# Recurrent stage: the halves of a tile run half a turn apart, and banks are waited for per gate

**Profile.** One profiled execution on the slowest core, in us unless ns is written; L12 is line 12 of the kernel. 1 busy time (PEld: TensorE's weight loads), 2 busy tenths in 40 slices (PEclk: granted clock), 3 DMA queues, 4 the chain that ended last, 5 costly groups with the idle time before them and its releaser, 6 DMA issues. The chain is left out here.

```text
span 889.7 us, 12620 instructions
## 1 busy us (share of the span) xinstructions
PE 772.6 (87%) x4589; PEld 648.3 (73%) x4589; DVE 549.2 (62%) x1304; ACT 446.6 (50%) x784; POOL 233.7 (26%) x459
## 2 busy tenths in 40 slices
PE   2998988898999999678867699898779999999994
PEld 1898756677888787455522577687769999899993
DVE  4466797776676676589857678696713333343333
ACT  1233885565666664445566477533643444434441
POOL 1033452211000000277400777232301211212112
PEclk9899999998999999879989699998979999999998
DMA  4321700000000000000000000000000000000001
GB/s 148 95 79 32 215 0 1 1 0 1 1 1 1 1 0 1 0 1 1 1 1 0 1 1 2 1 1 1 1 2 1 13 25 25 13 25 13 24 25 36
DMA packets 14653, 17.54 MB, mean 20 GB/s; under 512 B 1152, under 2 KB 10112, under 8 KB 14464
## 3 DMA queue, kind: packets, MB, share of 16 engines
q1 hardware_dynamic: 14592, 16.74, 6.2%
HBM read 12.54 MB, written 4.19 MB: 19 GB/s over the span
## 5 line engine op out<-in xcount | busy, mean ns | idle before, releaser
L662 ACT ACTIVATE gates<-ps,lbias 128x512 f32<-128x512 f32 (+1 forms) x252 | 149.4, 636 | 99.1 <-PE ps L111 92.7
L610 POOL TENSOR_TENSOR H<-hf,H 128x512 fp32r<-128x512 f32 (+1 forms) x36 | 51.7, 1435 | 235.8 <-DVE H L690 235.8
L109 PE MATMUL ps<-H,lstm 128*128 128x512 f32 (+1 forms) x252 | 95.4, 379 | 6.8 <-ACT gates L662 4.7
L110 PE MATMUL ps<-H,lstm 128*128 128x512 f32 (+1 forms) x252 | 93.5, 371 | 0.0
L111 PE MATMUL ps<-H,lstm 128*128 128x512 f32 (+1 forms) x252 | 93.3, 370 | 0.0
L1388 ACT ACTIVATE f_h<-ps 128x512 f32<-128x512 f32 x96 | 57.4, 598 | 69.8 <-PE ps L111 66.2
L130 DVE TENSOR_TENSOR f_a<-ps,f_a 128x512 fp32r<-128x512 f32 x32 | 22.1, 691 | 94.7 <-ACT f_a L123 94.7
L109 PE MATMUL ps<-hs,lstm 128*128 128x512 f32 (+1 forms) x144 | 55.1, 383 | 21.0 <-DVE hs L693 21.0
L681 DVE TENSOR_TENSOR hf<-gates,tanc 128x512 f32<-128x512 f32 (+1 forms) x72 | 66.9, 930 | 3.4 <-ACT tanc L649 2.6
L109 PEld LDWEIGHTS ps<-H,lstm 128*128 128x128 f32 x252 | 48.6, 193 | 19.2 <-ACT gates L662 8.2
L704 DVE TENSOR_TENSOR ig<-gates 128x512 f32<-128x512 f32 (+1 forms) x36 | 22.0, 611 | 65.0 <-ACT gates L662 65.0
(11 more groups left out here) (228 smaller groups left out, 1895.7 us busy)
## 6 DMA issues: line engine op xcount, KB each, us to landing
xt<-in_xt SPq DMA_DIRECT2D x16, 256.0 KB, 2.7
out<-f_res SPq DMA_DIRECT2D x16, 256.0 KB, 2.3
lraw<-in_lstm_w SPq DMA_DIRECT2D x1, 2048.0 KB, 8.8
late_raw<-in_late_w SPq DMA_DIRECT2D x1, 768.0 KB, 4.3
whole<-in_whole_w SPq DMA_DIRECT2D x1, 576.0 KB, 4.1
gnn<-in_gnn_w SPq DMA_DIRECT2D x1, 192.0 KB, 2.4
row_i<-in_src SPq DMA_DIRECT2D x1, 128.0 KB, 4.1
row_i<-in_dst SPq DMA_DIRECT2D x1, 128.0 KB, 3.8
```

The source lines that it names most:

```text
L109: nc.tensor.matmul(out, wh, xh, start=start, stop=False)
L110: nc.tensor.matmul(out, wh, xl, start=False, stop=False)
L610: nc.gpsimd.tensor_tensor(lo_, L.cols(hf[:, q, 0:L.n]), f32(hi_), ALU.subtract).then_inc(H_done, 1)
L662: nc.scalar.activation(gates[:, q, g, 0:L.n], ps[:, 4 * q + g, 0:L.n], ACT.Tanh if g == 2 else ACT.Sigmoid, bias=m.lbias[:, col:col + 1]). ...
```

**Starting point.**

- time, median of 3 (range): 891.35 us (891.24 to 892.74)
- profiled execution: its own time / its span: 891.9 us / 889.7 us
- mean granted TensorE clock: 0.946 of full speed
- busy over the span: TensorE, VectorE, ScalarE, GpSimd: 772.6, 549.2, 446.6, 233.7 us
- gate activations (line 662), first and last start: 89.6 to 368.7 us

**Computes.**

```python
for p in range(1, MAX_SKIP + 1):                 # 1, 2, 3, 4
    nw = Tv // p
    wins = h[:, :nw * p, :].reshape(Bv * nw, p, Hd)
    last = _lstm_last(Wih[p - 1], Whh[p - 1], bih[p - 1], bhh[p - 1], wins)
    h = h.at[:, jnp.arange(nw) * p + (p - 1), :].set(last.reshape(Bv, nw, Hd))

# one step, from zero state
g = x_t @ Wih.T + h @ Whh.T + bias
i, f, gg, o = jnp.split(g, 4, axis=-1)
c = sigmoid(f) * c + sigmoid(i) * tanh(gg)
h = sigmoid(o) * tanh(c)
```

**Change tried.** A list of cells (length p, turn i, step s, half q) now gives the order on ScalarE, VectorE and GpSimd, and TensorE has an order of its own by the same cells. Half 1 runs behind half 0, and its last step of a turn is held until the next turn, also of the next length, has begun. The place of the previous cell's tanh among the gates is given per cell. TensorE waits for a bank per gate, for the last activation that read that bank, and for the input by the groups of columns that it reads. GpSimd waits without the extra semaphore increment.

```diff
+class Cells:
+    def __init__(self):
...
+        for i in range(NG // 2):
+            for q in range(2):
+                self.add(1, i, 0, q, 2)
+        held = None
+        for p in range(2, SKIPS + 1):
+            for i in range(self.turns(p)):
+                self.add(p, i, 0, 0, 0 if held else 1)
+                if held:
+                    self.add(*held, 1)
+                self.add(p, i, 0, 1, 0)
+                self.add(p, i, 1, 0, 1)
+                for s in range(2, p):
+                    self.add(p, i, s - 1, 1, 0)
+                    self.add(p, i, s, 0, 2)
+                held = (p, i, p - 1, 1)
+        self.add(*held, 0)
+    def turns(self, p):
+        return {1: 8, 2: 4, 3: 4, 4: 2}[p]
...
             @block.tensor
-                    if L.before or not first:
-                        M, j, k1 = L.last(i, k)
-                        pe.wait_ge(gate_act, M.gate(j, k1))
...
+                def from_x(c):
+                    wait(pe, H_done, c.H_needed)
+                    xh, xl = in_H(c)
+                    for j, g in enumerate(c.gates):
+                        wait(pe, gate_act, c.bank_free[j])
+                        out_ = cols(c, ps[:, 4 * c.q + g, 0:c.n])
+                        last = mm3(nc, out_, W[:, HI, c.p - 1, 0, g, :], W[:, LO, c.p - 1, 0, g, :], xh, xl, True, c.s == 0)
+                        if c.s == 0:
+                            last.then_inc(gate_prod, 1)
+                def from_h(c):
+                    pe.wait_ge(h_done, c.before.carried)
+                    for g in c.gates:
+                        mm3(nc, ps[:, 4 * c.q + g, 0:c.n], W[:, HI, c.p - 1, 1, g, :], W[:, LO, c.p - 1, 1, g, :],
+                            hs[:, c.q, HI, 0:c.n], hs[:, c.q, LO, 0:c.n], False, True).then_inc(gate_prod, 1)
...
+                held = None
+                for p in range(2, SKIPS + 1):
+                    for i in range(cells.turns(p)):
+                        from_x(by[p, i, 0, 0])
+                        if held:
+                            from_h(held)
+                        from_x(by[p, i, 1, 0])
+                        from_x(by[p, i, 0, 1])
+                        from_h(by[p, i, 1, 0])
+                        from_x(by[p, i, 1, 1])
+                        for s in range(2, p):
+                            from_x(by[p, i, s, 0])
+                            from_h(by[p, i, s - 1, 1])
+                            from_h(by[p, i, s, 0])
+                            from_x(by[p, i, s, 1])
+                        held = by[p, i, p - 1, 1]
+                from_h(held)
...
             @block.scalar
-                    for j, g in enumerate(L.gates[k]):
-                        if j == 2 and k and L.last(i, k):
-                            tanh_cell(*L.last(i, k))
...
-                    if k == 0 and L.last(i, k):
-                        tanh_cell(*L.last(i, k))
+                for n, c in enumerate(order):
+                    for j, g in enumerate(c.gates):
+                        if j == c.tanh_at and n:
+                            tanh_cell(order[n - 1])
...
             @block.vector
+                    if n and c.tanh_at < 2:
+                        state(order[n - 1])
+
+                    v.wait_ge(gate_act, c.gate0 + 2)
                     ...
+                    if n and c.tanh_at == 2:
+                        state(order[n - 1])
```

More of the change, by code:

```diff
@@ L508, in _, with __init__, follow, add @@
                 slots(DEPTH, slot)
+class Cell:
+    def __init__(self, p, i, s, q, tanh_at):
+        self.p, self.i, self.s, self.q = p, i, s, q
+        self.nw, size = T // p, {1: 4, 2: 8, 3: 8, 4: 16}[p]
+        self.n = size * self.nw
+        self.gates = (0, 2, 3) if s == 0 else (0, 2, 1, 3)
+        self.end = s == p - 1
+        self.tanh_at = tanh_at
+        first = (2 * i + q) * size // GB
+        self.groups = range(first, first + size // GB)
+    def follow(self, cells):
+        at = cells.at
+        self.no = len(cells.order)
+        self.gate0 = at["gate"]
+        self.before = at.get(self.q)
+        self.bank_free = [at.get((self.q, g), 0) for g in self.gates]
+        self.H_needed = max(at.get(("H", g), 0) for g in self.groups)
+        for j, g in enumerate(self.gates):
+            at[self.q, g] = at["gate"] + j + 1
+        at["gate"] += len(self.gates)
+        at[self.q] = self
+        if self.end:
+            at["ended"] += 1
+            self.ended = at["ended"]
+            for g in self.groups:
+                at["H", g] = self.ended
+        else:
+            at["carried"] += 1
+            self.carried = at["carried"]
+        cells.order.append(self)
+class Cells:
+    def __init__(self):
+        self.order, self.at = [], dict(gate=0, ended=0, carried=0)
+        self.by = {}
+        for i in range(NG // 2):
[16 more added lines that the diff above has]
+        return {1: 8, 2: 4, 3: 4, 4: 2}[p]
+    def add(self, p, i, s, q, tanh_at):
+        c = Cell(p, i, s, q, tanh_at)
+        c.follow(self)
+        self.by[p, i, s, q] = c
 def l0_lstm(nc, m, x, whole_w):
@@ L525, in l0_lstm @@
         ps = m.ps
[L527 to L590, removed]
+        gate_prod, gate_act, parts, cell_done, tanh_done, h_raw, h_hi, h_done, H_done = [
+            ctx.enter_context(nc.semaphore(f"b_{n}")) for n in (
+                "gate_prod", "gate_act", "parts", "cell", "tanh", "h_raw", "h_hi", "h", "H")]
@@ L592, in l0_lstm, with in_H, cols @@
+        cells = Cells()
+        order = cells.order
+        W = m.lstm[:, :, :].rearrange("a k (p w g c) -> a k p w g c", p=SKIPS, w=2, g=4)
+        def in_H(c):
+            H = m.H[:, :, c.groups[0]:c.groups[-1] + 1, 0:c.nw * c.p, :].rearrange("a k g (w j) b -> a k g w j b", j=c.p)
+            return [H[:, k, :, :, c.s, :] for k in (HI, LO)]
+        def cols(c, ap):
+            return ap.rearrange("a (g w b) -> a g w b", w=c.nw, b=GB)
         with nc.Block() as block:
@@ L603, in _ @@
             def _(pool):
[L604 to L611, removed]
+                for n, c in enumerate(order):
+                    if c.end:
+                        hi_, lo_ = in_H(c)
+                        pool.wait_ge(h_hi, n + 1)
+                        nc.gpsimd.tensor_tensor(lo_, cols(c, hf[:, c.q, 0:c.n]), f32(hi_), ALU.subtract).then_inc(H_done, 1)
@@ L613, in _ @@
             @block.tensor
             def _(pe):
[L615 to L621, removed]
-                    if L.before or not first:
-                        M, j, k1 = L.last(i, k)
-                        pe.wait_ge(gate_act, M.gate(j, k1))
[L626 to L631, removed]
-                            last.then_inc(gate_prod, 1)
[L633 to L641, removed]
@@ L642, in _ @@
-                all_steps(step)
+                def from_x(c):
[6 more added lines that the diff above has]
+                        if c.s == 0:
+                            last.then_inc(gate_prod, 1)
@@ new lines, in from_h @@
+                def from_h(c):
[3 more added lines that the diff above has]
+                            hs[:, c.q, HI, 0:c.n], hs[:, c.q, LO, 0:c.n], False, True).then_inc(gate_prod, 1)
+                by = cells.by
+                for i in range(cells.turns(1)):
+                    for q in range(2):
+                        from_x(by[1, i, 0, q])
@@ L644, in _, with tanh_cell @@
+                from_h(held)
             @block.scalar
             def _(act):
[L646 to L652, removed]
-                    for j, g in enumerate(L.gates[k]):
-                        if j == 2 and k and L.last(i, k):
-                            tanh_cell(*L.last(i, k))
[L657 to L662, removed]
+                def tanh_cell(c):
+                    act.wait_ge(cell_done, c.no + 1)
+                    nc.scalar.activation(tanc[:, c.q, 0:c.n], cell[:, c.q, 0:c.n], ACT.Tanh).then_inc(tanh_done, 1)
@@ new lines, in _ @@
+                for n, c in enumerate(order):
+                    for j, g in enumerate(c.gates):
+                        if j == c.tanh_at and n:
+                            tanh_cell(order[n - 1])
+                        if g == 3 and c.before:
+                            act.wait_ge(h_raw, c.before.no + 1)
+                        act.wait_ge(gate_prod, c.gate0 + j + 1)
+                        col = 4 * (c.p - 1) + g
+                        nc.scalar.activation(gates[:, c.q, g, 0:c.n], ps[:, 4 * c.q + g, 0:c.n],
@@ L663, in step, with state @@
                                              ACT.Tanh if g == 2 else ACT.Sigmoid,
                                              bias=m.lbias[:, col:col + 1]).then_inc(gate_act, 1)
-                    if k == 0 and L.last(i, k):
-                        tanh_cell(*L.last(i, k))
-                all_steps(step)
-                L = loops[-1]
-                tanh_cell(L, L.turns - 1, L.steps - 1)
+                tanh_cell(order[-1])
             @block.vector
             def _(v):
[L673 to L681, removed]
```

(60 more changed lines are left out.)

**Estimate beforehand.** The prediction took TensorE to set the recurrent stage's pace beyond length 1, its large wait being for the state. Waits of 17.3 us plus 3 us of clock, less about 0.5 us for new gaps, gave 871.5 us, range 866 to 880.

**Effect.** Change in run time: -2.8%.

| | before | after |
|---|---|---|
| time, median (range) | 891.3 us (889.39 to 892.74) | 866.0 us (864.84 to 867.65) |
| ratio, 95% interval | | 0.9716 (0.9697 to 0.9734) |
| profiled execution: own time / span | 891.9 / 889.7 us | 865.93 / 863.8 us |
| mean granted TensorE clock | 0.946 | 0.959 |
| TensorE busy, the same 4589 matmuls | 772.6 us | 766.4 us |

What follows compares the result with a forecast made beforehand.

Steps and rivals of the forecast that it cites:

- 33 matmuls instead of 21 in the place of the wait: At each recurrent turn's beginning, half 1's held last product adds 2.8 us, covering the 2.1 us average state wait; removes 17.3 us.
- The first turn of length 2 keeps its wait: Nothing is held there, so its state wait, taken as the longest, 3.7 us, stays out of the 21.0 us removed.
- new gaps: Small new gaps were expected to take back about 0.5 us of the gain.
- The clock gives back 3 us: Recurrent-stage windows with waits ran at clock 0.91 and 0.89: 5 us of full-speed work, 3 us counted as gain.
- none or a short: Recurrent-stage windows with no state wait, or a short one, were said to have clock 1.00.
- Length 1 stays: Windows of one step were to stay unchanged, with 4.7 us waited for banks.
- ScalarE might not keep up where two state products stand back to back: From the third step on, gates could lag: 8 places at 1.6 us, kernel slower at 904 us; doubted, chance of slower 0.04.

**Why the prediction was right in its mechanism and short in its size.**

The forecast was 871.5 us; the kernel took 866.0 us. The main cause of the measured 25.3 us is the new order: the last product of half 1, held over into the next turn, stands where TensorE waited for the state at each turn's beginning, and the state comes earlier. This removed 17.2 us of waits, and with them the half-clock stretches behind some of them, 7.6 us in one pair of traces. With the order of before put back and the per-gate bank waits kept, the kernel took 893.53 us, ratio 1.0013: all of the gain was gone. With the banks waited for together in the new order it took 866.81 us, ratio 0.9722: all of it was there. With an earlier tanh but nothing held it took 889.13 us, ratio 0.9973.

Point by point:

- *33 matmuls instead of 21 in the place of the wait are 2.8 us more and cover a wait of 2.1 us on average.* Held at lengths 2 and 4, not by itself at length 3. TensorE's wait for the state fell from 21.0 to 2.3 us. In the second turn of length 2 the state's last operation ended at 152.63 us and TensorE came to it at 156.23 us, 3.6 us later; before, it stood still for 1.94 us. Of that shift the twelve matmuls made 2.8 us. The rest is the state itself: it was ready 4.3 us after the start of the last first-step matmul (148.35 us), against 7.1 us before (152.81 to 159.95 us). At length 3 the prediction priced the matmuls with the 0.23 us of 512 columns; at 336 columns they start 0.152 us apart, so twelve are 1.8 us, less than the waits there (3.68 us once, 2.0 us three times). In three turns TensorE came to the state 5.16 us after that matmul, and in the first turn 6.08 us. Before, the state was ready after 5.46 and 7.06 us, now after 3.9 and 4.2 us. With a state as late as before, about 1.9 us of waits would have been left at length 3 (an estimate: 3 x 0.30 + 0.98). So that these waits went whole is luck as far as the prediction goes, which had not counted on an earlier state.
- *Why the state came earlier.* In the second turn of length 2, counted from the same matmul, the cell's product on VectorE began after 0.45 us instead of 1.64 us, its tanh after 1.72 us instead of 3.43 us, and the first operation of the state took 0.69 us, where before it took 1.78 us beside a GpSimd operation. The place of the tanh alone does not do it: in the old order with the earlier tanh the state was ready after 7.06 us.
- *The first turn of length 2 keeps its wait, "which I take for the longest, 3.7 us".* Half right. It kept its wait: the first product with a state began at 140.97 us before and at 140.83 us after. But its wait was 3.0 us; the one of 3.7 us belonged to length 3's first turn, where a product was now held, and it went. Counted between starts of matmuls, 19.5 us of waits became 2.3 us, so 17.2 us went, where the prediction had 17.3 us less 0.5 us for new gaps, 16.8 us. That the two agree is in part luck: more was removed than it had, and more new gaps came.
- *The clock gives back 3 us.* This is the term that was mis-sized. It was read from two windows with a clock of 0.91 and 0.89, and cut by 2 us for the part that lay inside the waits. The slow matmuls of these two windows alone cost 4.2 us. Two more windows, from 140 and from 265 us, had 0.93, and the prediction left them out; theirs cost 3.2 us. All slow matmuls cost 8.1 us in the stage before and 0.5 us after, so this term was 7.6 us. Nor was a full clock the mark of "none or a short" wait: the window from 240 us, at 1.00, holds a wait of 2.03 us, as long as the one of 2.04 us in the window from 215 us, at 0.89. Taken alone, with the waits of the kernel before filled with matmuls of no use and nothing else gained, the clock term gave 892.17 - 887.2 = 5.0 us, ratio 0.9942 (0.9924 to 0.9960). The 7.6 us are those of one pair of traces, the 5.0 us a difference of medians of several executions, net of what the filling costs. Either is more than the 3 us.
- *Length 1 stays, with 4.7 us waited for banks.* Held in size: waits for banks were 4.7 us before and 5.3 us after. But 2.8 of the 5.3 us lie in the first turn of length 2, at 130.08 and 133.50 us, ahead of a product with a state that began no later for them.
- *ScalarE might not keep up where two state products stand back to back.* It kept up: from the first product with a state (140.83 us) on, TensorE waited for no gate. What these places did cost were waits for the state between the two products at length 3, 0.9 us once and 0.24 us three times.

With 17.2 and 7.6 in place of 16.8 and 3 the sum is 24.8 us; measured in the stage, 25.2 us. So the clock's was the term that was far off; that of the waits came out right only as a net.

The Trainium skill, "TensorE: Matmul & The Clock Gate", Part 1, says that the clock follows how busy the array has been lately. The kernel with its waits filled agrees: TensorE without gaps had 1.00 in every window from 140 to 290 us, where the kernel before had 0.93, 0.91, 0.89 and 0.93 in four of the six. The same part gives the distance between starts at half clock as columns divided by 1.2 GHz, 427 ns at 512 columns; the trace of the kernel before agrees, with starts at 142.68, 143.10 and 143.53 us. At full clock it gives 216 ns for 512 columns; the trace has 0.23 us, and that is used here.

Open: whether holding without the earlier tanh would do as well was not tried, and the share of holding across lengths is not settled: with the held step finished at the end of each length the kernel took 868.65 us, ratio 0.9741 (0.9717 to 0.9764), an interval that overlaps the change's own (0.9697 to 0.9734).

**What to carry to other kernels.**

Where TensorE waits once per turn for a short chain on the other engines, move independent products of the neighbouring turn into that place, and check from the timeline how many microseconds ahead of TensorE the awaited result then comes. Price such a wait twice: what it stands still, and the slower matmuls behind it, by adding (1 - clock) x length over all windows of the stage and not over the worst ones. Here that gives (0.07 + 0.09 + 0.11 + 0.07) x 25 = 8.5 us from 140 to 315 us, where the slow matmuls cost 8.1 us. Take the price of the matmuls that you move from their own number of columns: 0.152 us at 336, 0.23 us at 512. A wait made finer is worth nothing where another wait ends last: banks waited for together gave 866.81 us, per gate 866.0 us.

**What the runs showed of the hardware that was not expected.**

- Extra, useless matmuls in a wait made a kernel faster: 117 of them took it from 892.17 to 887.2 us, as TensorE then kept its full clock. Where the same 117 began up to 2.3 us late and ran past the state's arrival, the kernel took 892.61 us.
- Not every wait of the same length was followed by a slow stretch: waits of 1.9 to 2.0 us at length 2 were followed by full speed three times (160, 177 and 195 us), waits of 2.0 us at length 3 by a granted half clock twice (234 and 275 us) and by full speed once (255 us). In windows of 2.5 to 3 us behind them the granted clock was 0.50 (234.5 to 237.5 us, 275.5 to 278 us) and 1.00 (256 to 259 us).
- The clock did not fall during the wait at the beginning of length 2: behind 3.02 us of standing still TensorE went on at 140.97 us with a granted clock of 1.00 (141 to 142 us), and only then, with TensorE busy, it was 0.50 (142.5 to 145 us).
- A slow stretch was harmless where another engine set the pace: after the change one came at 133.5 us, while VectorE was busy for 23.96 of the 25 us from 115 to 140 us, and the first product with a state still began at 140.83 us, after a wait of 0.71 us for that state.
